# A transformer block in one launch: order of scores and maxima, places of moments, first unit on VectorE, low parts in halves

## The edit

The bursts of a block have two, three and three scores in place of three, three and two, and in each burst a score is followed by one maximum. The maximum of an index now has the other parity of head throughout, so that a score and its maximum lie in different halves of the rows. In three blocks the two items change places. The moments of the input of a later unit are taken in bursts 1 and 4, those of the sum in bursts 12 and 13. At the start, VectorE makes the high and low parts of the first unit's input, k and q (GpSimd did), GpSimd clears the values' tile (VectorE did), the mask is split later, and SyncE issues the stores of both k and q parts before the loads that read them back. In the experts, in the step after a single tile, the low part of the second weight is made in two halves, in slots 4 and 5, where it was one instruction in slot 5.

```diff
@@ -38,7 +38,7 @@
 CAP = T + GR
 
 RING_BANKS, MAX_BANKS = 4, 3
-BLOCK_OF = ((0, 1, 2), (3, 4, 5), (6, 7))
+BLOCK_OF = ((0, 1), (2, 3, 4), (5, 6, 7))
 BLOCKS, BURSTS = H * QT // 8, 3 * H * QT // 8
 LEAD = 34
 AHEAD = 4
@@ -51,10 +51,10 @@
 MAX_ROWS, SCORE_ROWS = MASK_ROW + 2, MAX_ROW + 2
 STACKED = ((0, 1, 0), (0, 0, 1))
 
-BLOCK_ITEMS = ((">k0", ">q0"), ("<at3", ">k1"), ("<tb1", "at0"), ("<o0", "<o1"),
-               (">q1", ">v0"), ("at1", ">v1"), ("tb0", ">>in0"), ("at2", ">>in1"))
-X_MOMENTS = {1: (0,), 3: (1,), 4: (2,), 5: (3,), 7: (4,)}
-SUM_MOMENTS = {11: (0,), 12: (1, 2), 13: (3,), 14: (4,)}
+BLOCK_ITEMS = ((">k0", ">q0"), (">k1", "<at3"), ("<tb1", "at0"), ("<o0", "<o1"),
+               (">q1", ">v0"), (">v1", "at1"), ("tb0", ">>in0"), (">>in1", "at2"))
+X_MOMENTS = {1: (0, 1, 2, 3), 4: (4,)}
+SUM_MOMENTS = {12: (0,), 13: (1, 2, 3, 4)}
 WEIGHT_LOADS = ((0, 2), (2, 4), (4, 8))
 WEIGHT_ORDER = (1, 0, 2, 3, 4, 5, 6, 7)
 START_ITEMS = ["in0", "in1", "k0", "q0", "k1", "q1", "v0", "v1", ">in0", ">in1"]
@@ -301,7 +301,7 @@
 
     def max_place(n):
 
-        m = n ^ 1 if n % 8 in (4, 5) else n
+        m = n ^ 1
         return m // 16, m // 8 % 2, m // 2 % 4, m % 2
 
     def spread_row(name):
@@ -457,13 +457,14 @@
                 for mt in range(2):
                     for kq in range(2):
                         keep_parts(0, kq, mt)
+                    for kq in range(2):
                         load_stack(0, 0, kq, mt)
-                    if mt == 0:
-                        load_ctx(1)
+                load_ctx(1)
+                keep_maxima(0, 0)
+                load_maxima(0, 0, 0)
                 load_x(2, *units[2])
-                for g in range(2):
-                    keep_maxima(0, g)
-                    load_maxima(0, 0, g)
+                keep_maxima(0, 1)
+                load_maxima(0, 0, 1)
 
             def period(u, par, now, before, after, after2):
                 if not after:
@@ -602,15 +603,15 @@
                                        ALU.subtract).then_inc(w_lo_pool, 1)
 
             def start(now, after):
-                pool.wait_ge(ctx_in, 16)
-                first_ctx(0)
+                pool.memset(vaug[:, :, :, :, :], 0.0).then_inc(cleared, 1)
+                pool.wait_ge(cleared, 1)
+                pool.memset(vaug[:, :, :, :, DH:DH + 1], 1.0).then_inc(cleared, 1)
                 pool.wait_ge(consts_made, 3)
                 root(pool, 0, x_var, x_root, 1)
+                first_ctx(0)
                 first_ctx(1)
+                low_of_weights((2,))
                 root(pool, 0, x_var, x_root, 2)
-                low_of_weights((2,))
-                for name in ("in0", "in1", "k0", "q0", "k1", "q1"):
-                    item(name, 0, *now)
                 low_of_weights(range(3, 8))
                 pool.wait_ge(rows_folded, 2)
                 for name in ("resid", "max0", ">in0", ">in1", ">ctx0", ">ctx1", "max1"):
@@ -816,6 +817,23 @@
                     dve.tensor_scalar(x, x, mv[:, 0, qt, 0:1], rstd[:, 0, qt:qt + 1],
                                       ALU.subtract, ALU.mult).then_inc(x_normed, 1)
 
+            def split(hi, lo, stage, up, ups, hi_made, lo_made):
+                dve.wait_ge(up, ups)
+                dve.tensor_copy(hi, staged[:, stage]).then_inc(hi_made, 1)
+                dve.wait_ge(hi_made, ups)
+                dve.tensor_tensor(lo, staged[:, stage], hi.bitcast(F32), ALU.subtract) \
+                    .then_inc(lo_made, 1)
+
+            def first_in(n):
+                split(a_hi[:, n], a_lo[:, n], stage_of["in" + "01"[n], 0][0], in_up, n + 1,
+                      in_hi_made, in_lo_made)
+
+            def first_parts(what, n):
+                if n:
+                    dve.wait_ge((k_out, q_out)[what], 16)
+                split(parts[:, what, 0], parts[:, what, 1], stage_of["kq"[what] + "01"[n], 0][0],
+                      qk_up, 2 * n + what + 1, qk_hi_made, qk_lo_made)
+
             def low_of_weights(turns):
                 for t in turns:
                     j = WEIGHT_ORDER[t]
@@ -846,20 +864,24 @@
                 dve.memset(nz[:, :, :], 0.0)
                 for step in range(QT + 1):
                     x_moments(step, 0, 0)
-                split_mask()
                 low_of_weights((0,))
                 first_norm(0, 0)
                 low_of_weights((1,))
-                for step in range(QT + 1):
-                    x_moments(step, 1, 1)
+                split_mask()
+                first_in(0)
+                first_in(1)
                 dve.wait_ge(cols_in, 16)
                 for l in range(2):
                     for k in range(KD):
                         dve.tensor_copy(v_bias[:, KD * l + k], col_of(l, 2, k).to_broadcast([P, P])) \
                             .then_inc(spread_made, 1)
-                dve.memset(vaug[:, :, :, :, :], 0.0).then_inc(cleared, 1)
-                dve.wait_ge(cleared, 1)
-                dve.memset(vaug[:, :, :, :, DH:DH + 1], 1.0).then_inc(cleared, 1)
+                first_parts(0, 0)
+                for step in range(QT):
+                    x_moments(step, 1, 1)
+                first_parts(1, 0)
+                x_moments(QT, 1, 1)
+                first_parts(0, 1)
+                first_parts(1, 1)
                 first_norm(1, 1)
                 fold_rows()
                 for m in range(LEAD):
@@ -1046,8 +1068,10 @@
                     item(name, u, *now)
 
             def period(u, par, now, before, after, after2):
-                def of_burst(scores):
-                    return [(8 * block + k, 8 * block + k + LEAD) for k in scores]
+                def burst(scores):
+                    for k in scores:
+                        score(u, 8 * block + k, par)
+                        highest(8 * block + k + LEAD)
 
                 def highest(m):
                     if m < 64:
@@ -1058,32 +1082,16 @@
                 for block in range(BLOCKS):
                     if block % 2 == 0:
                         pe.wait_ge(nm_in, 32 * (u * NG + block // 2 + 1))
-                    (e0, m0), (e1, m1), (e2, m2) = of_burst(BLOCK_OF[0])
-                    score(u, e0, par)
-                    score(u, e1, par)
-                    highest(m0)
-                    highest(m1)
-                    score(u, e2, par)
-                    highest(m2)
+                    burst(BLOCK_OF[0])
                     if block:
                         values(u, (2 * block - 1) // QT, (2 * block - 1) % QT, par)
                     elif before:
                         values(u - 1, NG - 1, QT - 1, 1 - par)
-                    (e0, m0), (e1, m1), (e2, m2) = of_burst(BLOCK_OF[1])
-                    score(u, e0, par)
-                    highest(m0)
-                    score(u, e1, par)
-                    score(u, e2, par)
-                    highest(m1)
-                    highest(m2)
+                    burst(BLOCK_OF[1])
                     for name in BLOCK_ITEMS[block]:
                         if present(name, before, after, after2):
                             item(name.strip("<>"), *whose(name, u, now, before, after, after2))
-                    (e0, m0), (e1, m1) = of_burst(BLOCK_OF[2])
-                    score(u, e0, par)
-                    score(u, e1, par)
-                    highest(m0)
-                    highest(m1)
+                    burst(BLOCK_OF[2])
                     values(u, 2 * block // QT, 2 * block % QT, par)
 
             run(pe, start, period, end)
@@ -1893,6 +1901,16 @@
             dve.tensor_tensor(w_lo[n % 2][:, c], w_raw[:, c], w_hi[n % 2][:, c].bitcast(F32),
                               ALU.subtract).then_inc(wlo_made, 1)
 
+        def first_half_of_lo(n, c):
+            dve.wait_ge(whi_made, n * 3 + c + 1)
+            dve.tensor_tensor(w_lo[n % 2][:, c, 0:I], w_raw[:, c, 0:I],
+                              w_hi[n % 2][:, c, 0:I].bitcast(F32), ALU.subtract)
+
+        def second_half_of_lo(n, c):
+            dve.tensor_tensor(w_lo[n % 2][:, c, I:KD * I], w_raw[:, c, I:KD * I],
+                              w_hi[n % 2][:, c, I:KD * I].bitcast(F32), ALU.subtract) \
+                .then_inc(wlo_made, 1)
+
         def lo_of_x(n, mt):
             k, rows = n % 2, tiles_of(n) * P
             dve.wait_ge(xhi_made, n * 2 + 2)
@@ -1961,12 +1979,15 @@
                 if alone(n + 1):
                     if it in (1, 3, 5):
                         lo_of_w(n + 1, it // 2)
-                elif it in ((3, 5, 6) if behind else (1, 3, 5)):
-                    lo_of_w(n + 1, {1: 0, 3: 0 if behind else 1, 5: 1 if behind else 2, 6: 2}[it])
+                elif behind and it == 5:
+                    second_half_of_lo(n + 1, 1)
+                elif it in ((3, 6) if behind else (1, 3, 5)):
+                    lo_of_w(n + 1, {1: 0, 3: 0 if behind else 1, 5: 2, 6: 2}[it])
                 if it == 4:
                     for mt in range(KD):
-                        if not alone(n):
```

(4 more changed lines are left out.)

## The computation

```python
x = x + tanh(g_xattn) * xattn(layernorm(x), ctx, mask, ...)   # x: 8 x 512 x 256, 16 heads of 16
x = x + tanh(g_ffn) * ffn(layernorm(x), ...)

def mha(x, ctx, ...):                # in xattn twice: cross (on ctx), then self (on x)
    q, k, v = x @ qw + qb, ctx @ kw + kb, ctx @ vw + vb
    scores = einsum('bqhd,bkhd->bhqk', q, k) / 4 + mask
    return softmax(scores) @ v       # then @ w + b, residual, layernorm
# xattn ends with gelu(x @ fi_w + fi_b) @ fo_w, residual, layernorm

def ffn(x, ...):                     # 8 experts, two for each token
    top_w, top_i = top_k(softmax(h @ gate_w.T), 2)
    return sum over experts of weight * ((silu(h @ w1.T) * (h @ w3.T)) @ w2.T)
```

## The kernel as it stood

| | |
|---|---|
| median of 3 runs (lowest to highest) | 1822.47 us (1821.68 to 1825.79) |
| the profiled execution, its span | 1824.35 us, 1822.6 us |

### Its profile

How to read it: one execution, slowest core, us unless ns; L and a number is a source line. 1 busy time by engine, 2 the same in 40 slices (tenths; PEclk the granted TensorE clock), 3 DMA queues, 4 the chain that set the end, 5 groups by cost and what they waited for, 6 DMA issues and landing times. The chain is left out here.

```text
span 1822.6 us, 35167 instructions
## 1 busy us (share of the span) xinstructions
PE 1693.1 (93%) x11784; PEld 1230.7 (68%) x11784; DVE 1432.2 (79%) x2810; ACT 1206.0 (66%) x2256; POOL 1167.4 (64%) x1062
## 2 busy tenths in 40 slices
PE   3999999999999999999979989829999999999996
PEld 2445555555555555555447888819999999999996
DVE  4889888888888888888827898876877777778874
ACT  2377777777777777777755545417777777777773
POOL 5457556675656755545457556655777778778776
PEclk8699999999999999999999999959999999999998
DMA  6656655556655546555318475646777677776772
GB/s 168 128 121 127 121 138 124 117 120 124 131 126 131 117 116 121 121 126 115 95 45 323 165 269 198 240 137 241 207 234 230 215 240 219 239 226 214 240 231 49
DMA packets 122921, 303.04 MB, mean 166 GB/s; under 512 B 24794, under 2 KB 44890, under 8 KB 122484
## 3 DMA queue, kind: packets, MB, share of 16 engines
q1 hardware_dynamic: 107860, 279.97, 53.7%
q0 software_dynamic: 13440, 17.93, 4.9%
q10 hardware_dynamic: 1440, 2.89, 0.6%
HBM read 198.46 MB, written 102.01 MB: 165 GB/s over the span
## 5 line engine op out<-in xcount | busy, mean ns | idle before, releaser
L798 DVE TENSOR_REDUCE nz<-ps 128x1 f32<-128x512 f32 x1024 | 637.4, 682 | 120.2 <-PE ps L982 117.8
L739 ACT ACTIVATE spare<-ps 128x512 f32<-128x512 f32 x1024 | 542.7, 603 | 136.7 <-PE ps L993 135.5
L2017 POOL TENSOR_TENSOR kq<-slices_f,kq 128x256 fp32r<-128x256 f32 x224 | 301.8, 1436 | 122.0 <-ACT kq L2075 116.0
L982 PE MATMUL ps<-kq 50*128 50x512 f32 x1024 | 306.5, 437 | 13.0 <-DMA kq<-parts_kept 10.8
L993 PE MATMUL ps<-kq 52*128 52x512 f32 x1024 | 280.4, 462 | 1.4 <-ACT spare L739 1.2
L993 PEld LDWEIGHTS ps<-kq 52*128 52x128 f32 x1024 | 113.9, 185 | 248.4 <-ACT spare L739 123.2
L1005 PE MATMUL ps<-spare,vaug 128*32 128x512 f32 x2048 | 273.8, 607 | 0.0
L982 PEld LDWEIGHTS ps<-kq 50*128 50x128 f32 x1024 | 150.3, 189 | 67.8 <-DVE nz L798 49.8
L1929 DVE TENSOR_TENSOR slices_f<-ps_f,slices_f 128x256 f32<-128x256 f32 x224 | 94.0, 420 | 120.3 <-ACT slices_f L2067 105.1
L2174 PE MATMUL ps_f<-kq 128*128 128x256 f32 x896 | 179.9, 284 | 5.9 <-DVE kq L1893 5.9
L2008 POOL DMA_INDIRECT out<-x_tok,targets x72 | 137.5, 1910 | 36.7 <-DMA out<-x_tok,targets 23.4
(11 more groups left out here) (258 smaller groups left out, 4018.2 us busy)
## 6 DMA issues: line engine op xcount, KB each, us to landing
we_raw<-in_experts_w SPq DMA_DIRECT2D x120, 896.0 KB, 5.0
kq<-parts_kept SPq DMA_DIRECT2D x384, 128.0 KB, 4.3
xs<-zeros SPq DMA_DIRECT2D x64, 518.0 KB, 7.6
parts_kept<-parts SPq DMA_DIRECT2D x64, 512.0 KB, 3.0
x_raw<-xs SPq DMA_DIRECT2D x32, 259.0 KB, 2.8
x<-sum_tok SPq DMA_DIRECT2D x16, 512.0 KB, 2.9
x_tok<-x SPq DMA_DIRECT2D x16, 512.0 KB, 4.3
x_tok<-in_x SPq DMA_DIRECT2D x8, 512.0 KB, 4.8
```

Of the source, the lines that this page charges most:

```text
L739: act.activation(probs[:, e % 8], ps[:, bank_of[e, u][0]], ACT.Exp, scale=SCALE).then_inc(exp_made, 1)
L798: dve.tensor_reduce(nz[:, g % 2, place:place + 1], ps[:, max_bank(u, m)], AX.X, ALU.max, negate=True).then_inc(max_made, 1)
L982: pe.matmul(ps[:, max_bank(u, m)], qst[block, u % 2, pair, qt * P:(qt + 1) * P], kst[block, u % 2, pair, :], start=True, stop=True).then_i ...
L2017: pool.tensor_tensor(u_lo[:, it], u_f[:, pq % UPS], u_hi[:, it].bitcast(F32), ALU.subtract).then_inc(ulo_made, 1)
```

## Timing with the edit

The edit hardly moved the run time (-0.34%).

The changed kernel takes 1817.12 us (median of 15 runs, 1811.94 to 1823.33) beside 1823.43 us for the kernel before (15 runs, 1821.68 to 1826.24). The ratio is 0.9966, with a 95% interval of 0.9956 to 0.9976: 0.34% faster, about 6 us. The profiled execution took 1817.78 us, with a span of 1816.1 us. Forecast were 1802 us, and 1784 to 1816.

The account below looks back on a forecast made before the run. Each stretch had its own limit: one dependency chain at the start, TensorE in attention (VectorE near behind), waits for weights' low parts in the experts. 1822.5 - 8 - 4 - 8 gave about 1802 us, range 1784 to 1816.

Parts of the forecast that it names:

- new start: Kernel start: input's parts about 4 us sooner, q parts loaded by 36 to 40 us, shift arriving whole: -8 us.
- experts' low parts in halves: Experts: most of TensorE's 5.9 + 5.8 us idle for low parts of weights goes: -8 us.
- Attention, -0.3 us in each of 16 units: Attention: TensorE is the limit, work unchanged, only waits can go; -0.3 us per unit, taken as -4 us.
- The item banks: Attention, within the slower case: shorter slack for these banks costs as much again as 0.2 us per block.
- strongest way to end slower: Attention: third exponential and shorter bank slack, +45 us against -16 elsewhere, about 1851 us; chance of slower 0.07.
- The waits for the maxima's banks: Attention: 30.5 us over 690 us, but weight loads overlap matmuls, so little is TensorE's own.
- the third exponential: Attention, last burst: makes TensorE wait about 0.2 us in each of the 128 blocks.

## Afterwards

### Why the prediction was right or wrong

The kernel took 1817.1 us, 6 us less than before (ratio 0.9966), where 1802 us, with 1784 to 1816, were forecast. The direction was right. The main cause of the miss is the new sizes of the bursts, two, three and three in place of three, three and two: with three, three, two put back and the rest of the change kept, the kernel took 1796.0 us. The sizes cost 21 us, and so hid most of what the other edits gained. With the old places of the moments they cost as much: 1822.3 us against 1800.2.

| edit | forecast | measured |
|---|---|---|
| new start | -8 | -5.9 at the first exponential |
| experts' low parts in halves | -8 | -4.9 |
| attention, order of scores and maxima, halves of the rows, places of items | in the next line | -12.8 |
| attention, places of the moments | in the next line | -4.3 |
| attention, sizes of the bursts | in the next line | +21.1 |
| attention, all three | -4 | +4.1 by runs, +5.4 in the trace |

The middle three are differences of medians: 1800.2 less 1813.0, 1796.0 less 1800.2, and 1817.1 less 1796.0; 1813.0 us is the kernel with the new start and halves and the old attention. The kernels were timed in three groups, beside 1823.4, 1824.8 and 1825.1 us of the kernel before. By their ratios to it the three differences are -13.9, -6.6 and +24.6 us, so each of them is known to some 3 us.

Of the 15 us between forecast and result, attention makes 8 to 9, the experts 3 and the start 2. With attention at -4 us the time would have been about 1809 us, inside the range (an estimate: 1817.1 less 8.1). The gelu and routing stage, which no edit touches and which stood at nothing in the sum, was 1.2 us shorter: that much was luck.

- **Attention, -0.3 us in each of 16 units (4.8 us, taken as 4): the step that failed.** It came out at +4.1 us. The limit was put down to TensorE, the start and end of GpSimd's work had no term in the sum, and the cost of a longer last burst to three exponentials ahead of the next products with the values. That wait wasn't the price. The price came in two places that weren't looked at. First, GpSimd. It is busy for 63% of the span, but in every unit that prepares a cross-attention unit two ahead it works some 32 us with hardly a pause, from the fourth set of maxima to the last low part of the next unit's input. A set of 16 maxima ends with score 5 of every second block. Under three, three, two that lies ahead of the block's items, under two, three, three behind them. So the set reached GpSimd 27.1 us into the unit in place of 25.6 (24.6 with three, three, two put back), and TensorE waited about 2 us in the first block of every second unit up to unit 10 (9.7 us in place of 7.75). With 2.4 us of GpSimd's work (the residual's bias) moved behind that run and nothing else changed, these blocks fell to 7.74 us and the kernel took 1807.5 us: this is 9.7 us of the 21, and shown by its own run.
- **The item banks.** The prediction had this only within its strongest way to end slower, as a slack that gets shorter. It is real: in blocks 3 and 7, whose two items are short (transposes), the third score of the last burst waits 0.30 us for ScalarE to clear an item's bank, and in block 8 0.24 us. Blocks 3 and 7 take 6.09 us in place of 5.63 with three, three, two put back, and block 8 5.75 in place of 5.62. Over 16 units blocks 3 and 7 make about 15 us, of which other blocks give back a part (block 2 takes 6.47 in place of 6.63). That the waits are the cause is read from the traces, and no run tested it.
- **The last unit** went from 47.6 to 51.8 us. With three, three, two put back it takes 48.6 us, and with the old places of the moments as well 46.2. TensorE's clock has a part in this. Its lower level, 1.2 GHz, was granted for 10.2 us of that unit in the changed kernel, 3.4 us before, 6.8 us with three, three, two, and not at all in the one of 46.2 us; the mean granted clock over the unit was 0.90, 0.96, 0.93 and 1.00. The last two of these kernels differ only in the moments' places, and the one has the lower level in block 6 (899.8 to 906.6 us): this block takes 7.44 us there and 4.87 in the other, which is all of their 2.4 us. In the changed kernel the clock fell at 901.5 us, after a gap of TensorE of 1.11 us and within one of 0.83 us, and rose at 908.3; it was low again from 918.5 to 921.9. The other part is ScalarE: it makes the gelu weights' high parts there at fixed bursts, and waited 3.19 us for the first of these weights to land, where it was 1.83 us before and 1.92 with three, three, two. The second block, where this wait lies, took 8.44 us, against 7.18 and 7.06. So 1.4 of the 3.2 us between 51.8 and 48.6 lie in that block. What made the clock fall where it did wasn't separated.
- **What attention gained was underrated.** The waits for the maxima's banks (30.5 us over 690 us) were taken to be hidden behind running matmuls. With the new order of scores and maxima, and the old sizes and moments, they fell to 9.5 us and the kernel was 12.8 us faster. In the traces 9.5 us of this are there by the end of attention, the rest comes behind it. That the one made the other is argued from the traces; the order wasn't split from the halves of the rows and the items' places.
- **Start: mechanism right, -8 mis-sized.** The input's parts were done 5.1 us earlier, and the stores left at 24 us (25 to 27 forecast). The last load landed at 40.7 us, not at 36 to 40: the twelve loads of both parts now land in one row, 0.9 us apart, the first at 30.9 us. The 34 maxima behind them kept VectorE's pace, so the 5.4 us did arrive whole, and with 0.5 us more. With the old attention stage they were still there at the last unit (5.8 us).
- **Experts: mechanism right, -8 mis-sized.** "Most of this goes" of the 11.7 us of waits: 6.8 us went. Each of the seven steps behind a single tile got 0.84 us shorter (17.37 to 16.53), 5.9 us in all, of which other steps gave back 1. The second half still comes behind slot 5's other work.
- **The way to end slower** named the third exponential, at 0.2 us in each of the 128 blocks, and as much again for the banks. That is 51 us and not the 45 of its sum. The weight loads of the products with the values do show more waits for exponentials (18.0 us, 53 times, against 3.9 us, 16 times), most of them of 0.36 us. But such a load stands 0.36 us behind the last one also where it waited for nothing that the profile shows, and the blocks with most of these waits didn't grow for it: block 2 takes 6.47 us (6.78 before), block 6 6.55 (6.85). In a block with long items, the fifth, it is 7.56 us in place of 7.78. Only its other half, the banks, was there.

### What to carry to other kernels

Busy shares tell nothing of an engine whose work comes in one unbroken run: look for the longest stretch without a gap, at what starts it and who needs its end, and count how much later the start comes and how much earlier the end is wanted. When the order of issue changes, go through every counter that a group closes (here 16 maxima) and every resource taken in turn (here four banks), and see on which side of the long items each event now falls. An edit in several parts is best timed in parts: this one held -12.8, -4.3 and +21.1 us, and kept with bursts of three, three, two it takes 1796.0 us, 1.7% below the kernel before.

### What the runs showed that I had not expected

VectorE slowed down beside GpSimd. In the start of the changed kernel its cast of 128 x 512 took 0.43 us at 17.58 us, and 1.23 and 1.48 us beside GpSimd's five subtractions of 128 x 512; the subtraction took 1.66 in place of 0.69 us.

```profile
27.89 1.23 DVE L822 CAST parts<-staged 128x512 fp32r<-128x512 f32 x1 [2.79 <-DMA parts_kept<-parts]
29.15 1.66 DVE L824 TENSOR_TENSOR parts<-staged,parts 128x512 fp32r<-128x512 f32 x1
30.74 1.48 DVE L822 CAST parts<-staged 128x512 fp32r<-128x512 f32 x1
32.25 1.63 DVE L824 TENSOR_TENSOR parts<-staged,parts 128x512 fp32r<-128x512 f32 x1
```

GpSimd's line of the same stretch:

```profile
26.26 7.07 POOL L602 TENSOR_TENSOR w_lo<-spare,w_hi 128x512 fp32r<-128x512 f32 x5
```

Each of the four lasts about as long as one of GpSimd's (7.07 / 5 = 1.41 us), and in the kernel before the same five took 6.14 us. The Trainium skill ("SBUF — State Buffer", Who interferes with whom) says that VectorE and GpSimd share a pair of ports: a VectorE instruction with two inputs in SBUF contends for it with a GpSimd one that reads SBUF, a cast can, and the one that comes second waits for the whole instruction of the other. The trace agrees for VectorE. GpSimd's five became only 0.93 us longer, less than the 2.2 us that the four take alone. It shows in the kernel before too, in the experts. A low part of 128 x 1792 began 0.01 us ahead of a subtraction of GpSimd and took 2.02 us, and GpSimd's took 2.61 us. In the next slot two subtractions of GpSimd (1.99 us) and VectorE's low part began together, and that one took 3.89 us: 1.99 and 1.90.
